# Another order of the same operations, with products of neighbouring key blocks side by side

### Which function is being tuned?

```python
x = x + attn_a(layernorm(x))   # 16 query heads, one shared key/value head, keys and queries from a latent
x = x + ffn(layernorm(x))      # recurrent: c = f*c + i*g over 32 steps of 512 rows; h = tanh(x@wo.T + c_final@uo.T + bo)
x = x + attn_b(layernorm(x))   # 16 heads, each with its own keys and values
x = x + ffn(layernorm(x))      # the same weights again
...
att = softmax(where(causal, q @ k.T / 4, -inf))   # per head: 512 queries, 512 keys, 16 wide
y = (att @ v) @ Wproj
```

### What was edited?

Only the table of orders is replaced, for every engine and both passes. The items and their number are the same, and so are all functions. In full steps of the new TensorE lists these products stand directly side by side: p3.2 p3.3, p0.2 p0.3, p2.1 p2.2 p2.3 in both passes, p1.2 p1.3 in A and p1.1 p1.2 in B. An `x` (scores for the maxima) or an `e` stands between them before.

```diff
--- before.py
+++ after.py
@@ -91,40 +91,38 @@
 
 TABLES = {
     "A": {
-        "PE": {0: "p3.2 x", 1: "p3.3 x m1", 2: "x", 3: "y3", 4: "x x lat yT0 x x p0.0 yT1 x", 6: "q0",
-               7: "x o0", 9: "o1 kv x", 11: "x", 12: "p0.1 v0", 13: "p0.2", 15: "p0.3 x x", 16: "v1",
-               17: "p1.0 m2 sT0", 20: "x x sT1", 21: "p1.1 x q1 x p1.2 x p1.3", 22: "a0 g0 x a1 x x",
-               24: "g1 x x a2 g2 x x", 25: "a3 x", 26: "g3 x", 27: "a4 x x g4 x a5 m3 x", 28: "x g5 x",
-               29: "x p2.0 x", 30: "xT0", 32: "h0", 34: "x p2.1", 35: "p2.2 y0", 36: "x m0",
-               37: "p2.3 x h1 x x", 38: "y1", 39: "p3.0 x", 40: "x xT1", 42: "x y2 p3.1", 43: "x"},
-        "ACT": {1: "n3 m1", 4: "lat yT0 yT1 q0", 7: "q0+", 9: "kv", 14: "n0", 15: "v0", 16: "v1", 17: "m2 sT0",
-               20: "kv+", 21: "sT1", 22: "q1 g0", 24: "g1 g2", 25: "n1 g3 g4 q1+", 26: "m3 g5", 30: "xT0",
-               32: "h0", 35: "m0 n2", 36: "h1", 42: "xT1"},
-        "DVE": {2: "m1 y3", 3: "w3", 4: "lat", 5: "yT0", 6: "yT1", 7: "q0", 8: "po0 po1", 9: "po2",
-               10: "kv po3 po4", 12: "m2 sT0", 15: "sT1", 16: "q1 w0 lx0", 20: "w1 lx1", 22: "lx2", 24: "c0",
-               27: "lx3", 29: "lx4", 31: "m3", 32: "c1", 33: "s0 xT0", 35: "y0", 37: "m0 s1", 40: "y1",
-               42: "y2 w2", 43: "xT1"},
-        "POOL": {11: "por", 15: "q0+", 21: "kv+", 22: "lxr", 29: "q1+"},
-        "SP": {0: "load", 2: "st3", 5: "d1", 8: "d2", 11: "wq0", 14: "wk0", 17: "st0", 20: "st1", 23: "res",
-               26: "store", 29: "d3", 32: "wq1", 35: "d0", 38: "st2", 41: "hst"},
+        "PE": {0: "x p3.2 p3.3 x", 2: "x m1", 3: "y3", 4: "x x lat x", 6: "x yT0 p0.0 x yT1 x q0", 7: "x",
+               8: "x o0", 9: "o1", 10: "kv x", 11: "x p0.1", 14: "m2 p0.2 p0.3", 15: "x v0", 17: "q1 x",
+               19: "sT0 p1.0", 21: "sT1 x y0 p1.1 x x a0", 22: "g0 x x a1 x g1 x x a2 x g2 x", 23: "x a3",
+               24: "x x g3 x p1.2 p1.3 a4", 25: "x g4 x", 27: "x a5", 28: "x m3 x g5 p2.0 x", 29: "v1",
+               31: "xT0", 32: "y1", 33: "x", 34: "p2.1 p2.2 p2.3 x m0", 37: "x h0 x x", 39: "xT1 p3.0 x",
+               41: "x", 42: "h1", 43: "y2 x p3.1 x"},
+        "ACT": {0: "n3", 1: "m1", 4: "lat yT0 yT1", 6: "q0", 7: "q0+", 11: "kv", 12: "m2", 16: "v0 n0",
+               17: "q1", 18: "sT0 kv+ sT1 q1+", 19: "g0 g1", 20: "g2", 23: "g3 n1", 27: "g4", 28: "m3 g5",
+               29: "v1", 31: "xT0", 34: "m0", 37: "n2", 38: "h0 xT1", 41: "h1"},
+        "DVE": {2: "m1 y3", 6: "lat yT0", 8: "w3 yT1 q0", 9: "po0", 10: "po1", 11: "po2 kv m2", 12: "po3 po4",
+               13: "q1 sT0", 15: "sT1 lx0", 16: "lx1", 17: "y0 lx2", 28: "c0", 31: "lx3 lx4", 33: "m3 c1",
+               34: "xT0 y1", 37: "m0 s0 w0", 40: "xT1 w1 s1", 41: "w2", 42: "y2"},
+        "POOL": {9: "q0+", 10: "por", 18: "kv+", 21: "q1+", 25: "lxr"},
+        "SP": {0: "d1", 2: "load", 5: "st3", 8: "wq0", 11: "d2", 14: "store", 17: "wk0", 20: "st0", 23: "st1",
+               26: "d3", 29: "wq1", 32: "d0", 35: "st2", 38: "res", 41: "hst"},
     },
     "B": {
-        "PE": {0: "x", 1: "p3.2 m1 p3.3", 2: "x", 3: "x", 4: "y3 x q0 x yT0", 7: "x x", 8: "k0 x yT1",
-               9: "x p0.0 x o0 o1 q1", 10: "p0.1 x", 12: "v0 x v1 p0.2 x sT0 sT1 p0.3 x x",
-               14: "k1 x a0 x x g0", 15: "x", 16: "a1", 17: "g1 x p1.0 x x", 19: "a2 m2 x", 20: "x g2 x",
-               21: "p1.1 x p1.2 x m3", 22: "p1.3", 24: "a3 g3 x", 25: "a4 x x g4 a5", 26: "x x g5 x h0",
-               27: "x y0", 29: "p2.0", 30: "xT0 x", 31: "m0", 32: "x", 33: "p2.1 x x", 34: "p2.2",
-               36: "x p2.3", 37: "x", 38: "h1 x p3.0", 39: "y1 x", 41: "y2 x", 42: "xT1 x", 43: "p3.1"},
-        "ACT": {1: "m1 n3", 4: "q0", 5: "yT0 q0+", 6: "k0 yT1", 8: "k0+ t0", 9: "t1", 10: "q1 v0 v1 sT0",
-               11: "sT1", 12: "k1", 13: "n0 g0", 14: "q1+", 16: "g1", 18: "m2", 21: "g2 n1", 22: "m3 k1+ g3",
-               25: "g4 g5", 27: "h0", 31: "xT0", 34: "m0", 35: "n2", 38: "h1", 43: "xT1"},
-        "DVE": {0: "m1", 2: "y3", 4: "q0", 5: "yT0", 7: "k0 yT1 w3", 9: "po0 po1 po2 q1", 10: "po3 po4",
-               12: "sT0", 13: "sT1", 16: "k1", 18: "lx0 lx1 w0", 21: "lx2", 22: "m2", 24: "c0", 25: "m3 lx3",
-               28: "w1", 29: "lx4", 32: "c1 y0", 35: "xT0", 37: "s0", 38: "m0", 40: "s1 y1", 41: "y2",
-               42: "w2", 43: "xT1"},
-        "POOL": {2: "b0", 3: "b1 q0+", 6: "k0+", 9: "por", 11: "r0 r1", 16: "q1+", 19: "lxr", 21: "k1+"},
-        "SP": {0: "hload", 2: "d1", 4: "st3", 7: "wq0", 9: "wk0", 12: "res", 14: "load", 17: "st0", 19: "x2st",
-               22: "d2", 24: "st1", 26: "store", 29: "d3", 31: "wk1", 34: "wq1", 36: "st2", 39: "d0", 41: "hst"},
+        "PE": {0: "q0", 1: "x p3.2 p3.3 x", 3: "x y3 k0 x", 5: "x yT0", 6: "x", 7: "yT1 p0.0 m1", 8: "x",
+               9: "o0 x", 10: "x o1 v0", 11: "v1 q1 x x", 12: "p0.1", 13: "sT0 x p0.2 p0.3 x sT1 k1 x x",
+               14: "a0 x x g0 x a1", 17: "x g1 x", 18: "a2 x m2 g2 p1.0 x a3 g3", 19: "x m3", 20: "x a4 x x",
+               21: "p1.1 p1.2", 23: "x g4 p1.3 x", 25: "x xT0", 27: "a5 x x", 28: "g5 x", 29: "p2.0 xT1",
+               31: "x", 33: "x", 34: "y0 x p2.1 p2.2 p2.3", 35: "x x", 36: "m0 h0 x", 37: "x y1", 38: "p3.0",
+               41: "x y2 x h1", 42: "x p3.1", 43: "x x"},
+        "ACT": {0: "q0", 1: "n3", 3: "k0", 5: "yT0 yT1", 7: "m1 q0+", 8: "v0 k0+ v1", 11: "q1 t0 sT0 sT1",
+               12: "k1", 14: "g0", 15: "t1 g1", 17: "n0 q1+ m2 g2 g3 k1+", 20: "m3", 23: "g4", 24: "n1",
+               27: "xT0 g5", 31: "xT1", 34: "m0", 36: "n2", 37: "h0", 40: "h1"},
+        "DVE": {0: "q0", 2: "y3", 3: "k0", 4: "yT0 yT1", 5: "w3 m1", 7: "po0 po1 po2", 8: "po3 po4",
+               10: "q1 sT0", 12: "sT1 w0", 14: "k1", 19: "lx0 lx1 lx2", 21: "m2 lx3", 25: "m3 lx4", 28: "c0",
+               29: "xT0", 31: "c1", 34: "xT1 y0", 36: "m0 y1", 38: "s0", 39: "y2", 40: "w1", 41: "s1 w2"},
+        "POOL": {4: "q0+", 5: "b0", 7: "por k0+", 12: "b1", 13: "r0", 14: "r1", 16: "q1+ lxr", 22: "k1+"},
+        "SP": {0: "hload", 2: "st3", 4: "d1", 7: "wq0", 9: "load", 12: "wk0", 14: "st0", 17: "store", 19: "d2",
+               22: "x2st", 24: "st1", 26: "wq1", 29: "d3", 31: "wk1", 34: "st2", 36: "res", 39: "d0", 41: "hst"},
     },
 }
 
```

### Where does the old version spend its time?

One profiled execution on the slowest core, in us unless ns is written; L12 is line 12 of the kernel. 1 busy time (PEld: TensorE's weight loads), 2 busy tenths in 40 slices (PEclk: granted clock), 3 DMA queues, 4 the chain that ended last, 5 costly groups with the idle time before them and its releaser, 6 DMA issues.

```text
span 4615.0 us, 112499 instructions
## 1 busy us (share of the span) xinstructions
PE 4297.2 (93%) x31120; PEld 2782.0 (60%) x31120; DVE 3406.1 (74%) x9165; ACT 2494.3 (54%) x4963; POOL 1699.4 (37%) x3343
## 2 busy tenths in 40 slices
PE   4999999999999999997899999999999999999920
PEld 2666666666666666665466666666666666666520
DVE  6788888888888888873777777777777777777522
ACT  2555556655566555552455555555555565555511
POOL 2333333333333333332343443433443344343224
PEclk7999999999999999997899999999999999999965
DMA  3223222232232322321444444443443444443257
GB/s 90 73 73 86 70 80 79 71 85 72 78 84 67 83 76 74 85 65 55 124 115 116 113 119 114 120 120 109 118 118 109 118 119 110 114 119 109 66 189 270
DMA packets 358519, 468.10 MB, mean 101 GB/s; under 512 B 54305, under 2 KB 307233, under 8 KB 358433
## 3 DMA queue, kind: packets, MB, share of 16 engines
q1 hardware_dynamic: 358432, 467.07, 35.5%
HBM read 286.53 MB, written 178.26 MB: 101 GB/s over the span
## 4 chain that ended last, share of the span: by engine, by line
PE 91%; issue 4%; POOL 2%; DVE 2%; DMA 1%; ACT 0%; SPq 0%; POOLq 0%; DVEq 0%; ACTq 0%
PE ps_w L940 39%; PE ps_y L1035 15%; PE ps_max L1004 14%; PE ps_exp L1020 13%; PE ps_w L956 6%; PE ps_max L1008 3%; PE ps_w L1060 1%; POOL x_in L565 0%; POOL xn L565 0%; PE ps_w L989 0%; POOL x_res L565 0%; DVE wh L704 0%; DVE ps_max L776 0%; DVE wl L706 0%; ACT probs L632 0%
## 5 line engine op out<-in xcount | busy, mean ns | idle before, releaser
L513 POOL TENSOR_SCALAR_AFFINE_SELECT probs<-probs 128x128 f32<-128x128 f32 (+2 forms) x2816 | 1072.2, 387 | 2088.8 <-ACT probs L632 2055.0
L632 ACT ACTIVATE probs<-ps_exp 128x512 f32<-128x512 f32 (+1 forms) x2816 | 1468.6, 560 | 595.4 <-PE ps_exp L1020 478.1
L776 DVE CUSTOM_DVE_ANT_0 ps_max<-ps_max,neg_mask 128x512 f32<-128x512 f32 (+1 forms) x2048 | 1269.1, 633 | 409.1 <-PE ps_max L1004 400.9
L1004 PE MATMUL ps_max<-ks,qs 96*128 96x512 bf16 (+3 forms) x4096 | 1057.3, 307 | 36.8 <-DVE row_max L776 23.1
L1020 PE MATMUL ps_exp<-qs,ks 98*128 98x512 bf16 (+3 forms) x4096 | 927.5, 302 | 2.1 <-ACT probs L632 2.0
L1035 PE MATMUL ps_y<-probs,v_sb 128*32 128x512 f32 (+3 forms) x8192 | 765.4, 446 | 4.6 <-POOL probs L513 4.5
L1004 PEld LDWEIGHTS ps_max<-ks,qs 96*128 96x128 bf16 x4096 | 379.8, 98 | 564.2 <-issue 259.5
L768 DVE TENSOR_REDUCE row_max<-ps_max 128x2 f32<-128x512 f32 (+1 forms) x768 | 511.0, 686 | 249.5 <-PE ps_max L1008 248.9
L644 ACT ACTIVATE gate<-ps_w,col 128x512 f32<-128x512 f32 x384 | 264.4, 689 | 658.4 <-PE ps_w L940 658.4
L1020 PEld LDWEIGHTS ps_exp<-qs,ks 98*128 98x128 bf16 x4096 | 345.7, 98 | 314.3 <-issue 115.0
L940 PE MATMUL ps_w<-tT_h,wh 128*128 128x512 f32 x768 | 358.1, 466 | 3.3 <-DVE tT_l L759 3.3
(11 more groups left out here) (113 smaller groups left out, 7131.7 us busy)
## 6 DMA issues: line engine op xcount, KB each, us to landing
scratch<-parts SPq DMA_DIRECT2D x576, 128.0 KB
qs<-scratch SPq DMA_DIRECT2D x256, 192.0 KB, 3.1
qs<-scratch SPq DMA_DIRECT2D x256, 128.0 KB, 3.1
x_dram<-x_new SPq DMA_DIRECT2D x64, 512.0 KB, 4.5
ks<-scratch SPq DMA_DIRECT2D x128, 192.0 KB, 3.5
x_in<-x_dram SPq DMA_DIRECT2D x40, 512.0 KB, 6.2
x_res<-x_dram SPq DMA_DIRECT2D x40, 512.0 KB, 4.5
x_in<-x SPq DMA_DIRECT2D x32, 512.0 KB, 4.5
```

Of the source, the lines that this page charges most:

```text
L513: pool.affine_select(out=pr, in_=pr, compare_op=ALU.is_ge, fill=0.0, base=0, pattern=[[0, k], [1, P]], channel_multiplier=-1).then_inc(S[" ...
L632: act.activation(probs[:, P_AT[u], 0:used], ps_exp[:, E_AT[u], 0:used], ACT.Exp)\
L776: dve.tensor_tensor_reduce(out=bank, in0=bank, in1=neg_mask[:, T - width:T], scale=1.0, scalar=LOWEST, op0=ALU.add, op1=ALU.max, accum_out ...
L1004: ins = pe.matmul(bank, qs[0:ROWS, 4 * g + j, qb * P:(qb + 1) * P], ks[0:ROWS, 4 * g if ph.shared else 4 * g + j, 0:width], start=True, st ...
```

### How fast was the old version?

| | |
|---|---|
| time, median of 3 runs | 4617.52 us (4615.95 to 4625.52) |
| the profiled execution: time, span | 4616.72 us, 4615.0 us |
| TensorE matmul busy | 4297.2 us (93%) |
| VectorE busy | 3406.1 us (74%) |
| ScalarE busy | 2494.3 us (54%) |
| GpSimd busy | 1699.4 us (37%) |
| mean granted TensorE clock | 0.964 |
| products (line 1035), TensorE busy | 765.4 us, 8192 matmuls |
| exp (line 632), mean of one | 560 ns |
| mask (line 513), mean of one | 387 ns |

### What happened to the run time?

The edit saved 1.2% of the run time.

The changed kernel takes 4564.76 us (median of 4 runs, 4558.85 to 4568.32) against 4617.51 us: a ratio of 0.9881 with a 95% interval of 0.9864 to 0.9898, faster by 52.7 us.

What follows compares the result with a forecast made beforehand. TensorE was taken to set the time: 4617.5 us less 77 us for products standing side by side gives 4541 us, plus 8 us for new waits and the passes' starts and ends gives 4549 us, range 4530 to 4585 us.

Steps and rivals of the forecast that it cites:

- TensorE bounds the steady part, and only its stream counts: Steady part of each pass: TensorE busy 999.65 and 1000.00 of 1000 us, so what leaves its stream leaves the time.
- A direct neighbour saves 0.24 us, read from one joined pair at the end of the second pass: TensorE, product directly behind another: costs 0.43 us instead of 0.67 us alone, saving 0.24 us.
- 77 us in all, of which 8 us are lost to new waits and to the ends of the passes: Both passes: 5 x 32 steps x 2 x 0.24 us saves 77 us; 8 us allowed for new waits, pass starts and ends.
- VectorE, ScalarE and GpSimd have room: Steady part of each pass: these three engines have room while TensorE is busy; no separate size given.
- Strongest way to the other side: held-back products keep the buffers of exp results, and scores wait for exp: Every step: two waits of one exp and one mask (0.56 + 0.39 us) cost 122 us, ending at 4662 us; slower 0.07.

### Why was the prediction right, and which term was off?

Main cause of the gain: five times per step in each pass, a product (a matmul group that uses 32 columns of the array for each of four heads) now follows another product directly, and each such neighbour saves 0.236 us of TensorE, which bounds the kernel. In pass A all of it arrived: a step fell from 63.89 to 62.73 us, 1.16 us or 5 x 0.23. With one operation put between the products again, TensorE's list alone touched, the kernel took 4656.18 us instead of 4564.76 us. Ten neighbours in a step of A and one of B, 32 steps each, at 0.236 us are 76 us of these 91 us; the rest are waits that this order made.

- *TensorE bounds the steady part, and only its stream counts*: right. In a window of 1000 us in pass A it was busy for 999.65 us before and 1000.00 us after, at a granted clock of 1.00.
- *A direct neighbour saves 0.24 us, read from one joined pair at the end of the second pass*: right in size. Fitted over steps of both kernels it is 0.236 us. It is mainly two pauses, 0.09 us ahead of a product that follows a score matmul and about 0.12 us behind it. That a single pair, read to 0.01 us, came so close is partly luck; five neighbours in a step of A gave 0.23 us each. The Trainium skill, "TensorEngine Tiling (Array Packing)", section "Key Properties", says that changing the tiling mode, and not just the tile, drains TensorE. The traces agree as far as a run of 32-column products costs 0.236 us beside its columns; the page has no price for it.
- *77 us in all, of which 8 us are lost to new waits and to the ends of the passes*: the gross sum was right, the 8 us were the mis-sized term: 77 us less the 52.7 us gained are 24 us. In pass B a step fell by 0.28 us and not by 1.16 us, about 28 us in 32 steps. 0.735 us per step of this is one wait, shown by two runs that each touch one item: with VectorE's copy of the first group's values moved five slots later the kernel took 4544.87 us, and with GpSimd's addition moved one slot earlier, the copy left alone, 4545.09 us, about 20 us below 4564.76 us both times. The copy started 0.06 us after that addition (1.28 us) and took 1.37 us instead of 0.29 us; the row maxima behind it came late, and TensorE's next scores for maxima waited. 32 steps of each pass give 37 us in A and 9 us in B; the other 7 us of the gain came at the ends of the passes, where the prediction had allowed for a loss, so that the time was 16 us above the forecast of 4549 us and inside its range of 4530 to 4585 us.
- *VectorE, ScalarE and GpSimd have room*: true as a share of busy time (VectorE 80% in pass B) and no guard at a place. TensorE has two buffers for the scores of which VectorE takes the maxima, and that is all its slack there.
- *Strongest way to the other side: held-back products keep the buffers of exp results, and scores wait for exp*: did not happen in the changed kernel, where 1.6 us of TensorE's idle time in all are marked as waits for exp, as against 2.0 us. The mechanism is real all the same: with the products pulled together in the old order, ScalarE's exp waited 176.2 us for them instead of 102.5 us, and some scores waited for exp.

The side-by-side products did not suffice alone, in the one way that was tried. In the old order, with TensorE's products pulled together and nothing else moved, the products cost 702.2 us instead of 765.4 us, but the kernel took 4617.83 us, no change: scores for maxima that came after a product now came before it, found their buffers in use and waited for VectorE, and other waits, some of them for exp, took the rest. The new order of the other items turns the saving into time; which of its many moves do that was not tried one by one. Still open is a wait of 0.26 us per step of B, ahead of a transpose whose buffer VectorE frees late; it is in the trace of the changed kernel and was not tested.

### What carries over to other kernels?

Price a change of order at the places where it acts: an accident in the old trace (here a step in which the operation between two products drops out) gave the saving of a neighbour within a few per cent (0.24 us against 0.236 us). Then ask for each pair of engines what newly meets: an average with room to spare does not tell that a copy on VectorE falls on a long GpSimd operation just where TensorE has two buffers of slack. And an operation that costs TensorE time can be the time that another engine needs; take it away from there, and it comes back as a wait.

### What did the hardware show beside this?

In this kernel a VectorE copy from SBUF to SBUF (128x256, 0.28 to 0.29 us by itself) is held up by GpSimd operations that have begun before it. Begun 0.06 us after an addition of two SBUF operands (1.28 us), it took 1.37 us; begun 0.02 us after a mask (0.41 us), 0.53 us; beside the last of several masks, 0.50 us. It ended 0.15 us after the GpSimd operation each time. Begun 0.17 us before the addition, it took 0.34 us, and then too it ended 0.15 us after a mask that was still running. In one place of the kernel before it was the other way round: a copy begun 0.05 us after a mask took 0.28 us, and the mask 0.48 us instead of 0.29 us. Row maxima, which read PSUM, ran beside GpSimd's next addition, as long as this one, at their usual 0.7 us. The Trainium skill, "SBUF — State Buffer", section "Terms", says of the port pair that VectorE and GpSimd share: "Lock-allocated, exclusive, held for the full instruction". These lengths of the copy agree with it.

Waits can also be larger than they are marked: in the stretch of pass B where the scores for maxima waited, 0.79 us were lost between the starts of matmuls, and 0.31 us stood in the timeline as idle. The distance of start times, compared with the same operations elsewhere, shows all of it.
